# Order of score and key products within a half step of the heads stage

### What is the reference?

```python
qkv = einsum('nsd,ed->nse', x, qkv_w) + qkv_b
q, k, v = ...                                   # [8 batches, 16 heads, 512, 8]
energy = einsum('nhqd,nhkd->nhqk', q, k)
attention = softmax(energy / sqrt(8), axis=-1)
out = einsum('nhqk,nhkd->nhqd', attention, v)
```

### What does the change do?

In each half step TensorE used to issue score, key product, score, key product. Now it issues both scores and then both key products. The waits of each product stay with it; no other engine's program changes.

```diff
                     for hh in (2 * half, 2 * half + 1):
                         if ahead:
                             score(i, s + LEAD, hh)
+                    for hh in (2 * half, 2 * half + 1):
                         keys(i, s, hh)
                     if half == 0 and (s >= 1 or finish):
                         values(i, s - 1)
```

### Where does the old version spend its time?

One profiled execution on the slowest core, in us unless ns is written; L12 is line 12 of the kernel. 1 busy time (PEld: TensorE's weight loads), 2 busy tenths in 40 slices (PEclk: granted clock), 3 DMA queues, 4 the chain that ended last, 5 costly groups with the idle time before them and its releaser, 6 DMA issues.

```text
span 1051.3 us, 16796 instructions
## 1 busy us (share of the span) xinstructions
PE 911.4 (87%) x4978; PEld 602.6 (57%) x4978; DVE 719.4 (68%) x1808; ACT 620.4 (59%) x1329; POOL 567.2 (54%) x679
## 2 busy tenths in 40 slices
PE   4687766798998999999899998899999998999960
PEld 2345444687886555555555555455555545888850
DVE  3788987456456887877787877876867754654642
ACT  4677654463453677767666676666766775544420
POOL 1557767372555557557668577266374412125565
PEclk9878876799998999999999999999999999999985
DMA  8990001243431000000000000001000001334442
GB/s 312 403 342 33 19 16 39 62 125 89 128 94 31 11 11 21 1 13 26 4 21 21 3 27 13 1 18 33 1 21 1 21 1 45 85 104 125 125 140 73
DMA packets 76150, 69.90 MB, mean 66 GB/s; under 512 B 8864, under 2 KB 61472, under 8 KB 75680
## 3 DMA queue, kind: packets, MB, share of 16 engines
q1 hardware_dynamic: 67008, 51.44, 15.1%
q0 software_dynamic: 8192, 16.79, 5.3%
q10 hardware_dynamic: 864, 0.60, 0.2%
HBM read 26.86 MB, written 41.94 MB: 65 GB/s over the span
## 4 chain that ended last, share of the span: by engine, by line
PE 60%; DVE 16%; POOL 12%; issue 5%; ACT 3%; DMA 2%; SPq 1%; POOLq 0%; DVEq 0%; ACTq 0%
PE banks L1538 9%; PE banks L1570 9%; PE banks L1558 8%; PE banks L1484 7%; POOL xs L1118 4%; PE banks L1458 4%; PE banks L1460 3%; PE banks L1459 3%; PE banks L1470 3%; PE banks L1272 3%; DMA res<-in_x 2%; POOL room L1209 2%; DVE mpad_odd L681 2%; DVE res L485 2%; PE banks L1528 2%
## 5 line engine op out<-in xcount | busy, mean ns | idle before, releaser
L970 ACT ACTIVATE wstage<-banks 128x512 f32<-128x512 f32 x512 | 276.3, 600 | 122.5 <-PE banks L1558 121.5
L1538 PE MATMUL banks<-room 128*128 128x512 f32 x512 | 224.7, 445 | 10.5 <-DVE mpad_odd L681 8.1
L1558 PE MATMUL banks<-qpm,room 128*128 128x512 f32 x512 | 202.6, 399 | 1.3 <-ACT wstage L970 1.2
L1209 POOL TENSOR_TENSOR room<-krow,cols 128x512 fp32r<-128x512 f32 x128 | 129.8, 1046 | 118.5 <-ACT krow L959 118.5
L681 DVE TENSOR_REDUCE mpad_even<-banks 128x1 fp32r<-128x512 f32 x256 | 163.7, 683 | 39.3 <-PE banks L1538 37.9
L681 DVE TENSOR_REDUCE mpad_odd<-banks 128x1 fp32r<-128x512 f32 x256 | 163.4, 683 | 34.7 <-PE banks L1538 32.8
L1135 POOL DMA_INDIRECT ybuf<-ys,yslots x128 | 122.0, 953 | 97.7 <-DMA ys<-yrow 48.4
L1538 PEld LDWEIGHTS banks<-room 128*128 128x128 f32 x512 | 99.3, 194 | 71.2 <-DVE mpad_odd L681 35.5
L1570 PE MATMUL banks<-wstage 128*32 128x512 f32 x1024 | 138.1, 612 | 2.0 <-issue 2.0
L1118 POOL DMA_INDIRECT xs<-xn_ff,slots x96 | 93.9, 978 | 68.7 <-issue 51.2
L649 DVE TENSOR_TENSOR prod<-banks,gel 128x512 f32<-128x512 f32 x84 | 57.8, 689 | 94.0 <-ACT gel L932 93.9
(11 more groups left out here) (185 smaller groups left out, 1548.0 us busy)
## 6 DMA issues: line engine op xcount, KB each, us to landing
xs<-yrow SPq DMA_DIRECT2D x9, 2048.0 KB, 13.9
xin<-xs SPq DMA_DIRECT2D x168, 64.0 KB
ys<-yrow SPq DMA_DIRECT2D x42, 256.0 KB, 2.3
res<-in_x SPq DMA_DIRECT2D x8, 256.0 KB, 5.8
wstage<-in_wgate SPq DMA_DIRECT2D x1, 2048.0 KB, 10.0
ybuf<-ys,yslots POOLq DMA_INDIRECT x128
out<-res SPq DMA_DIRECT2D x8, 256.0 KB, 3.2
xs<-yrow SPq DMA_DIRECT2D x3, 512.0 KB, 9.3
```

Of the source, the lines that this page charges most:

```text
L970: act_e.activation(eb[:, n % EBUFS, h * S:(h + 1) * S], bank[KEY_BANKS[key % 3]][:, :], ACT.Exp, scale=SCALE_B).then_inc(m["st_exp"], 1)
L1209: pool.tensor_tensor(kp[:, hh, g, :], krow[:, :], cols[:, 6 + hh:7 + hh].to_broadcast([P, S]), ALU.mult).then_inc(m["kp_ready"], 1)
L1538: pe.matmul(bank[SCORE_BANKS[n % 3]][:, :], qp[:, g, t * P:(t + 1) * P], kp[:, hh, g, :], start=True, stop=True).then_inc(m["sc_ps"], 1)
L1558: pe.matmul(bank[KEY_BANKS[n % 3]][:, :], kp[:, hh, g, t * P:(t + 1) * P], qpm[:, g % 2, :], start=True, stop=True).then_inc(m["st_ps"], 1)
```

### What were the times without the change?

| what | value |
|---|---|
| median of 3 executions | 1054.1 us (1053.83 to 1055.47) |
| profiled execution, its own time | 1053.06 us |
| profiled execution, its span | 1051.3 us |
| PE / DVE / ACT / POOL busy in the span | 911.4 / 719.4 / 620.4 / 567.2 us |
| mean granted clock | 0.931 |
| scores L1538: first and last start | 328.8 and 853.4 us |
| PE / DVE / ACT busy from 380 to 440 us | 59.05 / 46.69 / 43.36 of 60 us |

### What did the forecast say?

The prediction took PE (TensorE) to bound the heads stage. Bank waits of 4 us plus exponential waits of 3 us, less 4 us from VectorE's earlier second score, gave +3 us: 1057 us, range 1047 to 1066 us.

### Faster or slower?

The edit hardly moved the run time (+0.43%).

The change makes the kernel slower by 0.43%: the ratio to before is 1.0043 with a 95% interval of 1.0028 to 1.0059, some 4.5 us. The medians are 1059.76 us after (20 executions, 1053.06 to 1064.03) and 1054.72 us before (20 executions, 1051.03 to 1057.42). The spans of the two profiled executions, 1057.2 and 1051.3 us, differ by 5.9 us, and as much lies between the first and the last key product (533.65 against 527.78 us). The loss therefore sits in the heads stage, and TensorE still bounds it.

The account below looks back on a forecast made before the run.

Parts of the forecast that it names:

- First term: Heads stage: the second score waits for VectorE to free a bank, no key product filling the wait; 4 us slower.
- Second term: Value products wait for exponentials of the step before; slack of 0.18 us becomes a 0.05 us wait, 3 us slower.
- Third term: Heads stage: VectorE gets its second score earlier and waits less; 4 us of 20 us comes back.
- The strongest way to the other side: VectorE's earlier start shortens PE's score waits by half of 20 us, bank waits unchanged: 1046 us; faster by over 0.2%: 0.30.

### Why was the prediction right?

The forecast was a slightly slower kernel, 1057 us, 3 us above before. The measured loss is some 4.5 us (ratio 1.0043, 1.0028 to 1.0059): the direction and the size came. The sum was made of three terms, which turned out as follows.

The main cause is that pairing the products shortens two distances that were only just long enough: the second score of a half step comes five products instead of six behind the score whose PSUM bank it reuses, and the exponentials that the value products need start one product later. At steps 0, 12 and 14 of a batch, where TensorE has no other work in between, either holds TensorE. In the old order the round trip of a score bank (1.26 us from the score's start until VectorE's maximum has released it) was hidden to within 0.04 us; in the new order the score's weight load waits 0.24 us, and the half step becomes some 0.12 us longer. And the value products, which started 0.11 to 0.15 us after their last exponential, now start 0.05 us after it, as soon as it lets them. With the new order in the first halves alone the score's wait cost 2.78 us at these steps; with it in the second halves alone the exponentials cost 3.31 us; in the full change the two together cost 3.52 us. Step 2, where VectorE is behind, adds 1.80 us of waits for a score bank. With the new order in the first halves alone, where the scores that wait are, the kernel took 1059.68 us against 1053.23, the whole loss; with it in the second halves alone, 1054.73 us.

First term, the second score's wait for its bank at 4 us, since no key product fills that wait any more: right in mechanism and size, 2.82 us at steps 0, 12 and 14 and 1.80 us at step 2, together 4.62 us. The picture behind it was half right. I took every such wait for a VectorE that is behind. This holds at step 2, where the key product no longer runs within a wait that ends at the same time (0.22 us in each batch). At steps 0, 12 and 14 VectorE is not behind: what counts is the length of one round trip against the number of products in between.

Second term, the value products' wait for exponentials at 3 us: right in mechanism, but wrong as a term to be added to the first. The slack of 0.18 us was to become a wait of 0.05 us at all 128 steps. The term let the exponentials start when the key product's 0.23 us are over; before the change the first of them starts 0.49 us after its key product (523.43 to 523.92 us), and the slack at these steps was some 0.08 us (0.13 us from the exponential to the value products, less 0.05 us, the shortest distance seen). So some 0.14 us is lost a time, but only at three steps of 16, where nothing stands between. With the new order in the second halves alone these places lost 3.31 us. In the full change this wait ends last and yet adds only 0.70 us, since the score's wait holds TensorE almost as long. With maxima and exponentials both cut to half their columns, so that both kinds of bank come free early, the two orders differ at these places by 0.32 us in all, and in time by 1.1 us (1040.54 and 1041.62): the order by itself costs next to nothing there.

Third term, 4 us back because VectorE gets its second score earlier: it did not show. Between 380 and 680 us VectorE waited for scores 28 times on one of its two tiles in both kernels, 21.4 us before and 22.5 us after, and on the other 15 times before and 21 times after (14.2 and 17.3 us). A score that comes early helps only if VectorE is what TensorE next waits for, and the half steps themselves had become longer. Whether some of it came back between steps 7 and 10 stays open: in the two kernels whose maxima cover only half the columns the new order won 3.93 us there, with unequal clocks. The strongest way to the other side, a faster kernel because VectorE's early start shortens later waits, did not come; its 1046 us does not follow from its own terms either, since half of 20 us off 1054 us gives 1044 us, or 1047 us with the second term.

So the sum came out for a mixed reason: a first and a second term of about the right size that count once where they meet (3.52 us at steps 0, 12 and 14, not 2.78 and 3.31 added), and a third that did not show. The two errors partly cancel, so that the total came as near as it did is in part luck.

### What carries over to other kernels?

With rotating PSUM banks, count what the engine issues from a product to the one that takes its bank again, and compare that with the round trip of the bank (here, for a score: 0.52 us to the reader's start, 0.68 us for the reader, 0.06 us back); a reordering that adds no work can still move one of these distances below it. Count in the same way from a product to the work that needs what is made of it. Spread products that share a rotation evenly; pairing them makes one distance longer and the other shorter, and it is the shorter one that can fall below the round trip. Waits that end at about the same place do not add: price each alone, and take the longest of them.

### What did the runs show of the hardware beside this?

Executions of one and the same kernel follow the granted clock in the main. In the 20 executions after, the time went from 1053.06 us at a mean granted clock of 0.941 to 1064.03 us at 0.920. With the time at the lower level (1.2 GHz) worked out as 2 x (1 - clock) x span, each microsecond at the lower level goes with some 0.2 us of time (0.23 in these 20; 0.09 to 0.25 in smaller sets of the other kernels and of before). For two kernels that differ by a few microseconds this is a large part: the two orders with maxima over half the columns only differed by 0.7 us in the median with clocks of 0.933 (old order) and 0.938 (new), in the mean. At equal clocks the new order would be some 3 us behind by this estimate (12 us less at the lower level times 0.2, added to the 0.7). For the change itself the part is smaller: the 20 executions after have a mean of 0.931 and 17 further ones of before 0.932, some 4 us more at the lower level, which by the same estimate is some 1 us. Sums by place in the traces were the steadier evidence: steps 0, 2, 12 and 14 lost the same amounts in nearly every batch.
